# Split biases stored to device memory as 128 rows of 512 bytes instead of 124, in an eight-core recommendation kernel

## Chip, cores and metric

One Trainium2 chip, eight cores, each with 128 of the 1,024 samples and all of the weights. The metric is the device time of the slowest core in microseconds, the median of several runs.

## Reference

```python
x0 = jnp.concatenate([u, it, num_vec, cat_vec], axis=-1)   # D = 41 * 64 = 2624
x = x0
for i in range(4):
    x = x0 * (x @ Wc[i] + bc[i]) + x                       # Wc: 2624 x 2624, fp32
h = jax.nn.relu(x0 @ W0 + b0)                              # 1024 wide
for i in range(3):
    h = jax.nn.relu(h @ Wh[i] + bh[i])
return jax.nn.sigmoid(jnp.concatenate([x, h], axis=-1) @ Wf + bf)
```

## The kernel before

Each core streams the weights (134 MB) through seven buffers `raw`, in the order of `TILES`, most of them as tiles of 128 rows of 10.5 KB; a buffer is loaded again when TensorE has done with the tile seven places earlier. ScalarE rounds a tile to a head `w_hi`, VectorE subtracts for the rest `w_lo`, and TensorE multiplies heads and rests of weights and samples, three products for each tile. The biases come in with the small inputs as a 128x128 tile whose first 124 rows hold values; they are split in the same way into `bias_hi` and `bias_lo`. SyncE, which issues every weight load, stores both to device memory (`bias_parts`) ahead of the load of tile 12, and ahead of later tiles reads parts of them back as rows of `fw_dense`, `fw_cross` and `rows`, which TensorE multiplies to add the biases. All of these transfers are issued on the same queue as the weight loads. GpSimd gathers 28 embedding columns by indirect transfers during the first 55 us.

Of the kernel before, what the change touches and what calls it, by code (L numbers as in the profile page):

```python
# [5 lines left out]
P = 128  # L6
# [141 lines left out]
BIAS_ROW0, _row = {}, 0  # L148
for _name, _n in (("M", 8), ("L0", 21), ("L3", 21), ("L1", 21), ("L2", 21), ("H", 24), ("wf", 8)):
    BIAS_ROW0[_name] = _row  # L150
    _row += _n
N_BIAS_ROWS = _row
L1_AT, L2_AT, H_AT = 0, 32, 64
N_HB = 8
HB = {"H0a": 0, "H0b": 1, "H1a": 2, "H1b": 3, "H2a": 4, "H2b": 5, "wf": 6}
# [73 lines left out]
def build(nc, stream, table, small_in, fold, out):  # L229
    f32, f32r, i32 = mybir.dt.float32, mybir.dt.float32r, mybir.dt.int32  # L230
    ALU, ACT = mybir.AluOpType, mybir.ActivationFunctionType
    bias_dram = nc.dram_tensor("bias_parts", (2, N_BIAS_ROWS * P), f32, kind="Internal").ap()
    n_up = len(LOOKED_UP)

    with ExitStack() as ctx:
# [77 lines left out]
        def _(sp):  # L313
            sp.dma_start(small[:], small_in).then_inc(s_small, 16)
            for i, (ph, t) in enumerate(TILES):
                if i == SP_BIAS_OUT:
                    sp.wait_ge(s_bias_split, 2)
                    for part_no, b in enumerate((bias_hi, bias_lo)):
                        sp.dma_start(bias_dram[part_no].rearrange("(p c) -> p c", c=P),
                                     b[0:N_BIAS_ROWS].bitcast(f32)).then_inc(s_bias_out, 16)  # L320
                if i == SP_FW_BIAS:
# [55 lines left out]
        def _(act):  # L377
# [32 lines left out]
            for i, (ph, t) in enumerate(TILES):  # L410
                at = (ph.name, t)
                if at == BIAS_HEADS:
                    nc.scalar.copy(bias_hi[0:N_BIAS_ROWS], bias[0:N_BIAS_ROWS]).then_inc(s_bias_split, 1)
                if at == V_SPLIT:
# [40 lines left out]
        def _(dve):  # L455
# [66 lines left out]
            for i, (ph, t) in enumerate(TILES):  # L522
                at = (ph.name, t)
                if at == BIAS_RESTS:
                    dve.wait_ge(s_bias_split, 1)
                    nc.vector.tensor_tensor(bias_lo[0:N_BIAS_ROWS], bias[0:N_BIAS_ROWS], bias_hi[0:N_BIAS_ROWS],
                                            ALU.subtract).then_inc(s_bias_split, 1)
# [393 lines left out]
```

## Time and profile before

| | |
|---|---|
| time, median of 3 runs | 419.89 us (lowest 419.18) |
| span of the profiled execution, slowest core | 418.4 us |
| spans of the eight cores | 413.1 to 418.4 us |
| busy: TensorE, VectorE, ScalarE | 383.2, 330.6, 273.7 us |
| share of the queue that carries the weight loads, of 16 DMA engines | 94.9% |
| moved | 135.46 MB, mean 324 GB/s |
| chain that ended last | TensorE 45%, DMA 38%, VectorE 9%, ScalarE 6% |

The span runs from the first to the last instruction of the slowest core. The DMA share counts the time of packets on the core's 16 DMA engines; the chain follows back from the last instruction what released each step.

### The profile page before, as it was taken

The page shows a single profiled execution, that of the slowest core. Times are in us where ns is not written, and L with a number is a line of the kernel's source. Part 1 is how long each engine was busy: PE and PEld are TensorE (multiplying, and loading weights), DVE is VectorE, ACT ScalarE, POOL GpSimd, SP SyncE. Part 2 cuts the span into 40 slices and gives each one's busy share as a digit, 9 for nine tenths or more (in the row PEclk, how much of TensorE's full clock was granted, in tenths as well). Part 3 has the DMA queues.
Part 4 walks back from the last instruction along what each step waited for, and adds up shares of the span by engine and source line. Part 5 has one row for each costly group of instructions (what it writes and reads, how often), then busy time and mean ns, then how long its engine had stood idle before and what let it go on. Part 6 is the DMA issues. An engine that isn't in the chain of part 4 may idle for free.

```text
span 418.4 us, 4549 instructions; the slowest of 8 cores (413.1 to 418.4 us)
## 1 busy us (share of the span) xinstructions
PE 383.2 (92%) x1806; PEld 320.8 (77%) x1806; DVE 330.6 (79%) x241; ACT 273.7 (65%) x227; POOL 50.5 (12%) x37
## 2 busy tenths in 40 slices
PE   0887689999999999999998999999999998899997
PEld 0565377978878998998886998988986766688776
DVE  1568767778687986878988797788869888899795
ACT  3566457565565875768866675866858776766673
POOL 3888820000000000001110000200000000000000
PEclk9989679999999999999999999999999999999999
DMA  7999999999999999999999999999999999999980
GB/s 228 326 322 310 263 344 344 338 345 340 338 348 345 344 333 334 344 342 336 336 341 348 346 334 339 336 338 348 320 320 345 339 352 332 339 339 348 322 289 16
DMA packets 17855, 135.46 MB, mean 324 GB/s; under 512 B 2357, under 2 KB 2758, under 8 KB 5158
## 3 DMA queue, kind: packets, MB, share of 16 engines
q1 hardware_dynamic: 16910, 134.19, 94.9%
q0 software_dynamic: 896, 0.92, 1.4%
q8 instruction: 15, 0.25, 0.2%
q10 hardware_dynamic: 28, 0.05, 0.0%
q14 instruction: 6, 0.05, 0.0%
HBM read 135.03 MB, written 0.13 MB: 323 GB/s over the span
## 4 chain that ended last, share of the span: by engine, by line
PE 45%; DMA 38%; DVE 9%; ACT 6%; issue 1%; SPq 0%; ACTq 0%; DVEq 0%
PE ps L642 43%; DMA raw<-stream 38%; DVE w_lo L563 7%; ACT w_hi L449 6%; PE ps L593 1%; DVE x L491 1%; PE ps L600 1%; DVE xT_hi L480 1%; ACT wfh L396 0%; PE ps L764 0%; ACT f_blocks L380 0%; PE ps L697 0%; PE ps L614 0%; ACT x0T_hi L402 0%; DVE x L508 0%
## 5 line engine op out<-in xcount | busy, mean ns | idle before, releaser
L563 DVE TENSOR_TENSOR w_lo<-raw,w_hi 128x2624 fp32r<-128x2624 f32 (+9 forms) x150 | 291.0, 1973 | 75.8 <-ACT w_hi L449 75.6
L449 ACT CAST w_hi<-raw 128x2624 fp32r<-128x2624 f32 (+9 forms) x150 | 242.3, 1645 | 102.1 <-DMA raw<-stream 98.4
L642 PE MATMUL ps<-w_hi,xT_hi 128*128 128x438 f32 (+3 forms) x252 | 59.3, 369 | 1.7 <-ACT w_hi L449 1.7
L642 PE MATMUL ps<-w_lo,xT_hi 128*128 128x438 f32 (+3 forms) x252 | 58.3, 364 | 1.0 <-DVE w_lo L563 0.9
L642 PE MATMUL ps<-w_hi,x0T_hi 128*128 128x512 f32 (+4 forms) x194 | 57.7, 375 | 1.0 <-ACT w_hi L449 0.9
L642 PE MATMUL ps<-w_hi,xT_lo 128*128 128x438 f32 (+3 forms) x252 | 57.4, 361 | 0.0
L642 PE MATMUL ps<-w_hi,x0T_lo 128*128 128x512 f32 (+4 forms) x194 | 56.3, 367 | 0.0
L642 PE MATMUL ps<-w_lo,x0T_hi 128*128 128x512 f32 (+4 forms) x194 | 51.2, 376 | 2.9 <-DVE w_lo L563 2.8
L642 PEld LDWEIGHTS ps<-w_lo,xT_hi 128*128 128x128 f32 (+1 forms) x252 | 45.8, 188 | 5.8 <-DVE w_lo L563 3.2
L642 PEld LDWEIGHTS ps<-w_hi,xT_hi 128*128 128x128 f32 (+1 forms) x252 | 45.0, 189 | 6.5 <-issue 4.0
L642 PEld LDWEIGHTS ps<-w_hi,xT_lo 128*128 128x128 f32 (+1 forms) x252 | 46.4, 188 | 2.7
L642 PE MATMUL ps<-w_hi,f_blocks 128*128 128x512 f32 (+6 forms) x98 | 28.7, 431 | 16.2 <-ACT w_hi L449 14.7
L351 POOL DMA_INDIRECT x<-table,idx_ok x28 | 41.9, 1497 | 13.1 <-issue 7.3
L642 PEld LDWEIGHTS ps<-w_lo,x0T_hi 128*128 128x128 f32 x194 | 34.2, 189 | 11.3 <-DVE w_lo L563 7.7
L642 PEld LDWEIGHTS ps<-w_hi,x0T_hi 128*128 128x128 f32 x194 | 36.3, 191 | 8.1 <-issue 3.4
L642 PEld LDWEIGHTS ps<-w_hi,x0T_lo 128*128 128x128 f32 x194 | 36.1, 189 | 4.5
L642 PE MATMUL ps<-w_lo,f_blocks 128*128 128x512 f32 (+6 forms) x98 | 29.2, 435 | 9.2 <-DVE w_lo L563 9.0
L642 PEld LDWEIGHTS ps<-w_hi,f_blocks 128*128 128x128 f32 (+1 forms) x98 | 18.2, 216 | 23.2 <-issue 20.9
L642 PEld LDWEIGHTS ps<-w_lo,f_blocks 128*128 128x128 f32 (+1 forms) x98 | 18.2, 217 | 17.1 <-DVE w_lo L563 15.4
L365 POOL TENSOR_TENSOR wfh<-x0T_hi,x0T_lo 128x512 f32<-128x512 f32 (+1 forms) x4 | 5.9, 1476 | 150.8 <-ACT h L425 111.3
L642 PE MATMUL ps<-w_hi,hT_hi 128*128 128x512 f32 x48 | 19.7, 410 | 0.0
L402 ACT CAST xT_hi<-ps 128x512 fp32r<-128x512 f32 (+1 forms) x12 | 6.4, 534 | 19.8 <-PE ps L593 19.8
(73 smaller groups left out, 182.6 us busy)
## 6 DMA issues: line engine op xcount, KB each, us to landing
raw<-stream SPq DMA_DIRECT2D x60, 1312.0 KB, 17.9
raw<-stream SPq DMA_DIRECT2D x29, 1024.0 KB, 16.4
raw<-stream SPq DMA_DIRECT2D x6, 1313.0 KB, 18.7
raw<-stream SPq DMA_DIRECT2D x4, 1280.0 KB
raw<-stream SPq DMA_DIRECT2D x4, 512.0 KB, 15.2
raw<-stream SPq DMA_DIRECT2D x3, 656.0 KB
raw<-stream SPq DMA_DIRECT2D x2, 867.0 KB, 12.8
raw<-stream SPq DMA_DIRECT2D x2, 704.0 KB
```

What stands on the lines that cost most here:

```text
L351: nc.gpsimd.indirect_dma_start(out=x0[:, at:at + EMB], out_offset=None, in_=table, in_offset=bass.IndirectOffsetOnAxis(ap=idx_ok[:, j:j + ...
L365: nc.gpsimd.tensor_tensor(y_tmp[:, 0:(b - a) * P], heads, rests, ALU.add).then_inc(s_y_sum, 1)
L402: nc.scalar.copy(st_hi[stationary(kind)][:, a:b, :].rearrange("p t c -> p (t c)"), z).then_inc(s_head[kind], 1)
L449: nc.scalar.copy(slot(w_hi, i, a, b), slot(raw, i, a, b)).then_inc(s_hi, 1)
L480: nc.vector.tensor_tensor(kept[block2], z[block2], kept[block2], ALU.subtract).then_inc(s_fw, 1)
L491: nc.vector.scalar_tensor_tensor(x[:, a:b], z, 1.0, x0[:, a:b], ALU.add, ALU.mult).then_inc(s_x, 1)
L563: nc.vector.tensor_tensor(slot(w_lo, i, a, b), slot(raw, i, a, b), slot(w_hi, i, a, b), ALU.subtract).then_inc(s_lo, 1)
L593: mm = nc.tensor.transpose(ps[:, TURN_BANK, j * P:(j + 1) * P], src[:, col:col + P], ident)
L600: return nc.tensor.matmul(ps[:, ph.bank0 + c, 0:w], sel[k, mark, :], rows[k, 0:w], start=start, stop=False, skip_group_check=not start)
L642: return nc.tensor.matmul(ps[:, ph.bank0 + c, 0:n], st[where, pos, :], moving[where, a:a + n], start=start, stop=stop, skip_group_check=ph ...
```

## The change

`N_BIAS_ROWS` becomes 128. The split of the biases then covers 128 partitions, the store moves all 128 rows of each tile (64 KB instead of 62 KB), and the internal tensor `bias_parts` has 2 x 16,384 elements instead of 2 x 15,872. The four rows added are zeros. Where each bias lies and what is read back stay as they were.

```diff
@@ -149,7 +149,7 @@
 for _name, _n in (("M", 8), ("L0", 21), ("L3", 21), ("L1", 21), ("L2", 21), ("H", 24), ("wf", 8)):
     BIAS_ROW0[_name] = _row
     _row += _n
-N_BIAS_ROWS = _row
+N_BIAS_ROWS = P
 L1_AT, L2_AT, H_AT = 0, 32, 64
```

The lines that use it:

```python
bias_dram = nc.dram_tensor("bias_parts", (2, N_BIAS_ROWS * P), f32, kind="Internal").ap()
...
sp.dma_start(bias_dram[part_no].rearrange("(p c) -> p c", c=P),
             b[0:N_BIAS_ROWS].bitcast(f32)).then_inc(s_bias_out, 16)
...
nc.scalar.copy(bias_hi[0:N_BIAS_ROWS], bias[0:N_BIAS_ROWS]).then_inc(s_bias_split, 1)
...
nc.vector.tensor_tensor(bias_lo[0:N_BIAS_ROWS], bias[0:N_BIAS_ROWS], bias_hi[0:N_BIAS_ROWS],
                        ALU.subtract).then_inc(s_bias_split, 1)
```

## Rows read from the trace of the kernel before

**Rows 1.** Stretches: start:end us, length, busy per engine, TensorE clock, DMA share, GB/s.

```profile
46.00:48.00 2.00, 1.81 (x5) 0.97 (x4) 1.97 (x3) 0.57 (x1) 1.99 (x1) 0.50 1.09 342
48.00:50.00 2.00, 2.00 (x6) 0.81 (x4) 2.00 (x5) 1.33 (x1) 1.46 (x3) 0.50 1.09 140
50.00:52.00 2.00, 0.80 (x4) 0.29 (x2) 1.97 (x3) 0.00 (x0) 1.73 (x2) 0.50 0.94 233
...
58.00:62.00 4.00, 4.00 (x21) 3.61 (x20) 3.25 (x4) 2.38 (x1) 0.00 (x0) 0.97 1.03 344
```

**Rows 2.** Timeline: start, us, engine, line, operation, idle before it.

```profile
35.28 0.42 SPq L319 DMA_DIRECT2D bias_parts<-bias_hi  x1
35.75 0.42 SPq L319 DMA_DIRECT2D bias_parts<-bias_lo  x1
...
53.75 2.38 ACT L449 CAST w_hi<-raw 128x2624 fp32r<-128x2624 f32 x1 [4.42 <-DMA raw<-stream]
```

**Rows 3.** Chain that ended last, in order of time: start, us, what.

```profile
17.44 41.16 DMA raw<-stream x2
```

## Prediction
> Where the change acts, the weight stream bounds the kernel. The chain that ended last runs through stream loads for 41.16 us from 17.44 on [rows 3], and the DMA engines are busy for about the whole time at some 340 GB/s [rows 1]. The change removes no work: the split of the biases covers four more partitions, and each store grows from 62 to 64 KB. It changes how the stores are cut into rows, and so perhaps how evenly they fall on the DMA engines.
>
> The two stores are issued at 35.28 and 35.75 us [rows 2] behind loads already queued; a load takes some 18 us to land, so they should run at about 48 to 52 us. There the rate falls to 140 and 233 GB/s with the engines still busy, against 344 GB/s a little later, and ScalarE then waits 4.42 us for a weight tile [rows 1, 2]. The bytes missing in that dip, (344 - 140 + 344 - 233) x 2 us = 630 KB, are worth 1.8 us of stream. The new stores, 131 KB at 344 GB/s, need 0.4 us, so an even spread could give back up to about 1.4 us, most of which should reach the end, since loads stay on the chain. Against this, gathers and a TensorE at half clock share the stretch, so part of the dip may be theirs. I take the gain as a little over 1 us of 419.89.
>
> The Trainium skill, "DMA: Bandwidth & Descriptors", section "Why a DMA increments its semaphore by 16 and not by 1", says that a transfer uses the largest number up to 16 of engines that divides its slowest dimension: 4 for 124 rows and 16 for 128; no row here shows it.
>
> The strongest way to a slower end is that small packets on every engine delay every load, where now only some are held up; a dip twice as deep would cost another 1.8 us and end at 421.7 us.
>
> I predict 418.6 us, 80% range 416.0 to 420.6; faster by over 2%: 0.02, within 2%: 0.965, slower by over 2%: 0.015.

## Result

The changed kernel is a little slower, not faster.

| | before | changed |
|---|---|---|
| time, median of 22 runs each | 419.19 us | 420.51 us |
| ratio, with its 95% interval | | 1.003 (1.0018 to 1.0042) |
| the same on one other chip (11 runs of the changed kernel, most with a slowed pair of cores) | | 1.008 (1.0025 to 1.0134) |
| mean core span on that chip | 419.01 +- 0.10 us | 420.38 +- 0.19 us |
| span of the profiled execution, slowest core | 418.4 us | 418.6 us |
| mean of its eight core spans | 415.5 us | 415.4 us |

"Mean core span", here and below, is the mean over the pairs of cores 0 and 1, 2 and 3, 4 and 5, 6 and 7 whose granted clock stayed above 0.955 in a run, since in many executions other pairs ran at 0.93 or less and took longer; the figure behind +- is the standard error over the pairs. It uses the undisturbed pairs of every run, and so tells a few tenths of a microsecond apart where single times scatter by 1 us. Chips differ: the kernel before had 413.2, 415.3, 415.4 and 419.0 us on the four chips of the experiments, so each kernel is compared with the kernel before on its own chip.

The two profiled executions do not show the 1.3 us: on the mean of eight cores the changed kernel's is no longer than that of before, while its 85 undisturbed pairs have a mean of 416.3 us. So the difference is not read from their spans, and a rate from one profile is a hint, not a price. What the change did to the stores is in the page; first the line of before, then that of after:

```profile
DMA packets 17855, 135.46 MB, mean 324 GB/s; under 512 B 2357, under 2 KB 2758, under 8 KB 5158
```

```profile
DMA packets 17887, 135.47 MB, mean 324 GB/s; under 512 B 2381, under 2 KB 2790, under 8 KB 5190
```

There are 32 packets more: 8 are the added rows of 512 bytes, and 24 are packets of 4 bytes. On cores whose landings are recorded in full the semaphore of the stores counts up 10 times before and 32 times after. Of the ten on core 0, two come at 36.7 and 37.5 us, right behind the issues, and eight from 47.9 us on, when the rows move: four for each store. The 32 are 16 for each, so 12 more engines for each of two stores, which are the 24 packets of 4 bytes. So the 124 rows lay on four engines, 31 on each, and the 128 rows lie on all 16, 8 on each. The Trainium skill, "DMA: Bandwidth & Descriptors", section "Why a DMA increments its semaphore by 16 and not by 1", has the rule that gives just this, the largest number up to 16 that divides the slowest dimension; the packets and landings here agree with it.

The stretch of [rows 1] on the changed kernel's slowest core, core 2, and then on core 3, in the same columns:

```profile
48.00:50.00 2.00, 0.95 (x4) 0.42 (x3) 1.97 (x2) 1.96 (x2) 2.00 (x1) 1.00 1.16 336
50.00:52.00 2.00, 1.63 (x6) 0.86 (x6) 2.00 (x4) 0.26 (x1) 1.70 (x2) 1.00 1.06 122
52.00:54.00 2.00, 0.00 (x0) 0.00 (x0) 1.97 (x5) 2.00 (x1) 1.39 (x3) 1.00 0.82 261
62.00:90.00 28.00, 27.80 (x142) 25.63 (x141) 21.26 (x9) 17.69 (x10) 0.00 (x0) 1.00 1.00 334
```

```profile
48.00:50.00 2.00, 2.00 (x6) 1.06 (x5) 2.00 (x5) 0.89 (x1) 1.46 (x3) 0.50 1.01 348
50.00:52.00 2.00, 0.80 (x4) 0.29 (x2) 1.97 (x4) 0.84 (x1) 1.73 (x2) 0.50 1.11 368
62.00:90.00 28.00, 28.00 (x146) 26.16 (x145) 23.03 (x11) 19.14 (x11) 0.00 (x0) 1.00 1.00 339
```

The dip of [rows 1] is still there, 122 GB/s from 50 to 52 us on core 2, and not on core 3. The other cores show the same in both kernels: from 48 to 54 us one core of each pair falls below 180 GB/s (before: cores 1, 3, 4 and 6; changed: 0, 2, 4 and 6), and its partner stays at 300 or more. Of the gathers' packets, which take 84 ns at the median, 9 to 15 on each stalled core take 1 to 3.6 us at that place, and at most one on each partner; the loads' packets there are slow too (before, from 48.5 to 50.5 us, 564 ns at the median on core 3 and 394 on core 2). The profile of a stretch gives packets, MB and share of the 16 engines' time by queue; `software_dynamic` is the queue of the gathers, `hardware_dynamic` that of the loads and stores. Before, from 48 to 54 us, on the stalled core 3 and then on its partner, core 2:

```profile
q1 hardware_dynamic: 350, 1.31, 74.5%
q0 software_dynamic: 86, 0.08, 24.9%
```

```profile
q1 hardware_dynamic: 405, 1.97, 94.2%
q0 software_dynamic: 89, 0.10, 6.6%
```

With about as many packets the gathers take four times the engines' time on the stalled core. In both kernels they take 25 to 34% of it on the stalled cores in this stretch and 6 to 9% on the partners, while all rows of the stores, 248 at 27 ns, would be 7% on either. The even spread gave nothing back here: from 48 to 54 us the eight cores move 289 GB/s on the mean in both kernels.

What differs between the two profiles lies behind it. From 62 to 90 us, with the DMA share at 1.00 on all cores, the kernel before moves 342 to 346 GB/s on its eight cores, the changed kernel 333 to 339. The same stretch of before, cores 2 and 3:

```profile
62.00:90.00 28.00, 28.00 (x146) 26.20 (x145) 23.58 (x11) 19.58 (x11) 0.00 (x0) 1.00 1.00 346
62.00:90.00 28.00, 27.17 (x134) 23.41 (x132) 20.55 (x9) 17.65 (x9) 0.00 (x0) 1.00 1.00 342
```

One more difference is in the timeline of SyncE. On core 0, first before, then changed, the load behind the stores:

```profile
36.66 0.68 SPq L319 DMA_DIRECT2D bias_parts<-bias_lo  x1
37.38 5.35 SPq L341 DMA_DIRECT2D raw<-stream  x1
```

```profile
36.62 0.65 SPq L319 DMA_DIRECT2D bias_parts<-bias_lo  x1
37.32 0.47 SPq L341 DMA_DIRECT2D raw<-stream  x1
```

Before, the issue of this load took 5.35 us; after, 0.47 us. The counterpart of [rows 2] on the changed kernel's core 2 has a wait of 1.79 us for a weight tile instead of 4.42, and the chain still runs through stream loads there, as in [rows 3]:

```profile
37.89 0.74 SPq L319 DMA_DIRECT2D bias_parts<-bias_hi  x1
38.67 0.65 SPq L319 DMA_DIRECT2D bias_parts<-bias_lo  x1
```

```profile
51.74 2.38 ACT L449 CAST w_hi<-raw 128x2624 fp32r<-128x2624 f32 x1 [1.79 <-DMA raw<-stream]
```

```profile
67.79 20.28 DMA raw<-stream
```

### The profile page after: what moved, and what is told of

It is laid out like the page before. It is cut to its first block, busy times and chain, and to the rows that moved or that the text cites. A ratio compares the mean times of both kernels' runs of the same rounds, so it can differ in the third digit from the quotient of the medians.

```text
span 418.6 us, 4549 instructions; the slowest of 8 cores (413.3 to 418.6 us)
## 1 busy us (share of the span) xinstructions
PE 381.2 (91%) x1806; PEld 321.6 (77%) x1806; DVE 330.7 (79%) x241; ACT 272.7 (65%) x227; POOL 54.5 (13%) x37
## 4 chain that ended last, share of the span: by engine, by line
PE 44%; DMA 34%; DVE 11%; ACT 8%; issue 2%; SPq 1%; ACTq 0%; DVEq 0%
PE ps L642 41%; DMA raw<-stream 34%; DVE w_lo L563 9%; ACT w_hi L449 6%; PE ps L593 1%; DVE xT_hi L480 1%; PE ps L600 1%; DVE x L491 1%; ACT xT_hi L387 1%; SPq L341 0%; DVE hT_lo L473 0%; ACT wfh L396 0%; PE ps L764 0%; ACT f_blocks L380 0%; ACT x0T_hi L402 0%
## 5 line engine op out<-in xcount | busy, mean ns | idle before, releaser
L642 PE MATMUL ps<-w_hi,xT_lo 128*128 128x438 f32 (+3 forms) x252 | 58.4, 366 | 0.0
L642 PEld LDWEIGHTS ps<-w_hi,xT_lo 128*128 128x128 f32 (+1 forms) x252 | 47.3, 192 | 2.8
L351 POOL DMA_INDIRECT x<-table,idx_ok x28 | 45.8, 1637 | 13.5 <-issue 8.2
L642 PE MATMUL ps<-w_hi,f_blocks 128*128 128x512 f32 (+6 forms) x98 | 27.1, 418 | 17.6 <-ACT w_hi L449 15.8
L642 PE MATMUL ps<-w_lo,f_blocks 128*128 128x512 f32 (+7 forms) x98 | 27.9, 423 | 10.6 <-DVE w_lo L563 10.5
```

The costliest lines, as they stand in the source:

```text
L351: nc.gpsimd.indirect_dma_start(out=x0[:, at:at + EMB], out_offset=None, in_=table, in_offset=bass.IndirectOffsetOnAxis(ap=idx_ok[:, j:j + ...
L642: return nc.tensor.matmul(ps[:, ph.bank0 + c, 0:n], st[where, pos, :], moving[where, a:a + n], start=start, stop=stop, skip_group_check=ph ...
```

## Experiments

All differences are of the mean core span, to the kernel before on the same chip; the changed kernel's own is +1.37 +- 0.22 us.

**124-row stores put back into the changed kernel.** Everything else is as changed.

```diff
-                        sp.dma_start(bias_dram[part_no].rearrange("(p c) -> p c", c=P),
-                                     b[0:N_BIAS_ROWS].bitcast(f32)).then_inc(s_bias_out, 16)
+                        sp.dma_start(bias_dram[part_no, 0:124 * P].rearrange("(p c) -> p c", c=P),
+                                     b[0:124].bitcast(f32)).then_inc(s_bias_out, 16)
```

> The changed kernel in all (tensor of 2 x 16,384 elements, split over 128 partitions), but each store again moves 124 rows. If the slower time of the changed kernel comes from how its 128-row stores are spread over the DMA engines (the page after has 32 packets more than before for 8 rows more, so 24 of the added packets are others than rows), this takes the time of before, about 419.2 us, ratio 0.999 to 1.001. If it comes from where the tensor's parts lie in device memory (a distance of 64 KB instead of 62 KB between the parts), it takes the time of after, about 420.5 us, ratio 1.002 to 1.004.

Measured: 415.31 +- 0.19 against 415.42 +- 0.14 us, -0.11 +- 0.23. From 62 to 90 us its eight cores move 342 to 347 GB/s, as before the change. Neither the size and place of the tensor nor the wider split costs anything; the whole difference lies in the two stores.

**Each 124-row store four times** (to four copies).

```diff
-                    for part_no, b in enumerate((bias_hi, bias_lo)):
+                    for copy in range(4):
+                        for part_no, b in enumerate((bias_hi, bias_lo)):
```

> The kernel before with each of the two 124-row stores issued four times, to four copies of the tensor. In the traces the rows of one engine follow each other at about 24 ns, so 62 rows on one of four engines take 1.5 us; fourfold 6 us on four engines. If stores that lie on few engines are the cheap ones because the rest of the stream goes on, the time is within 2 us of before (419 to 421). If each store costs the stream its share of the dip seen at 48 to 52 us (2 us), it takes 424 to 426 us.

**Each 128-row store four times**, the same edit to the changed kernel.

> The changed kernel with each of the two 128-row stores issued four times. If the spread is what costs the 1.3 us, the difference to the fourfold 124-row stores grows with the number of stores, to 4 to 5 us (about 424 us). If the spread costs nothing (the place in memory or something else does), the difference stays at 1.3 us or less.

Measured: 421.86 +- 0.20 us with 124 rows and 419.21 +- 0.34 us with 128 rows, +6.44 +- 0.25 and +3.79 +- 0.37. With many stores it is the four-engine form that is dearer, the reverse of the single pair. The 16-engine form is not free either: three more pairs cost 2.4 us more than the changed kernel's one, 0.8 us each. The stretches on core 0 of the kernel with fourfold 124-row stores say why:

```profile
50.00:52.00 2.00, 0.44 (x2) 0.19 (x2) 1.97 (x4) 1.18 (x1) 1.70 (x2) 1.00 0.39 104
52.00:54.00 2.00, 0.21 (x3) 0.17 (x2) 2.00 (x2) 1.20 (x1) 1.70 (x2) 0.56 0.25 76
```

A DMA share of 0.25 is four engines of 16. The other twelve have hardly anything to do, since the issue of loads is held back: SyncE's timeline on the same core has a store whose issue alone takes 7.34 us, and the next load goes out only at 52.8 us.

```profile
36.47 0.37 SPq L320 DMA_DIRECT2D bias_parts<-bias_lo  x1
36.89 7.34 SPq L320 DMA_DIRECT2D bias_parts<-bias_hi  x1
44.27 3.30 SPq L320 DMA_DIRECT2D bias_parts<-bias_lo  x1
```

This is what the cost of an uneven spread looks like; with one pair of stores it is not there. Behind the fourfold stores both forms have a lower rate than the kernel before, 327 and 330 GB/s on the mean from 62 to 90 us.

**The tensor filled early, from the inputs, without the stores.**

```diff
+            bias_in = small_in[0:N_BIAS_ROWS, SMALL_AT["bias"][0]:SMALL_AT["bias"][1]]
+            for part_no in range(2):
+                act.dma_start(bias_dram[part_no].rearrange("(p c) -> p c", c=P), bias_in).then_inc(s_bias_out, 16)
```

> The kernel before without its two stores in the stream: the tensor is filled instead from the small inputs at about 1 us, before the stream is at its rate, and both parts hold the unsplit biases, so they enter doubled and the output differs. In both traces one core of each pair (0 and 1, 2 and 3, and so on) falls for some 2 to 3 us to 81 to 190 GB/s between 48 and 54 us, where the stores run, and moves about 0.65 MB less by 62 us than its partner. If the stores cause that, no core shows it here and the time falls by 1.5 to 2 us, to 417.2 to 417.7 us. If something else at that place causes it (gathers, the half clock of TensorE), one core of each pair still shows it and the time is that of before, 419.2 us.

Measured: 416.04 +- 0.19 us, +0.62 +- 0.24. The run does not do what it was made for: its transfers land at 24 and 37 to 43 us instead of at the start, four engines each, so stores were moved by 10 to 25 us, not taken away. Cores 1, 2, 4 and 6, and less so 7, still slow down from 48 to 50 us, less than before (core 4, the lowest):

```profile
48.00:50.00 2.00, 1.97 (x6) 1.17 (x4) 1.59 (x1) 1.16 (x3) 1.70 (x2) 0.50 1.00 214
```

From 48 to 54 us the eight cores move 314 GB/s on the mean, against 289 in the kernel before. So the dip is there without the stores, and whether stores at that place deepen it, whatever their spread, is open from one profile each.

**The changed kernel again, and with the loads behind the stores held back.**

```diff
                 if i >= RAW:
-                    sp.wait_ge(s_pe, pe_after(i - RAW))
+                    sp.wait_ge(s_pe, pe_after(RAW if SP_BIAS_OUT <= i < 2 * RAW else i - RAW))
```

> The changed kernel itself, timed on the same chip as the next one and as the kernel before, so that the spans of its undisturbed cores can be set beside theirs. With the stores of 124 rows put back into the changed kernel the mean span of undisturbed cores was 415.3 us, and 415.4 us for the kernel before; the 20 undisturbed runs of the changed kernel have a mean of 416.3 us. If the 128-row stores cost the time, this is 0.7 to 1.2 us above the kernel before here too; if the 0.9 us was a matter of the chips, it is within 0.3 us of it.

> The changed kernel, but the two loads behind the stores (tiles 12 and 13) wait until TensorE has done tile 7, as tile 14 does. In the trace of before these loads were issued late: their issue instructions took 5.35 and 3.43 us on one core, 8.48 and 2.98 us on another, behind the stores of 124 rows, and on the mean of eight cores they were out at 43.7 and 46.7 us; in the trace of after at 38.0 and 41.0 us. If the early loads (a fuller queue from 38 to 48 us) are what costs the changed kernel its time, this is at the level of before, 0.7 to 1.2 us under the changed kernel. If the stores cost it because all 16 engines stop for them, the hold changes nothing or makes it slower, and it stays within 0.3 us of the changed kernel or above.

Measured on one chip: before 419.01 +- 0.10, changed 420.38 +- 0.19, held 420.35 +- 0.14 us. On the mean of eight cores the held loads go out at 44.8 and 45.5 us, close to the 43.7 and 46.7 us of before, and nothing comes back. The ratio of times to the kernel before is 1.0049 (0.9977 to 1.0121). From 62 to 90 us the held kernel moves 332 to 334 GB/s and the changed one on this chip 331 to 336; the kernel before was not profiled there. A later issue of the loads alone does not bring the time back.

**Both kinds of store in the changed kernel.**

```diff
+                    for part_no, b in enumerate((bias_hi, bias_lo)):
+                        sp.dma_start(spare[part_no].rearrange("(p c) -> p c", c=P),
+                                     b[0:124].bitcast(f32)).then_inc(s_bias_out, 16)
```

> The changed kernel, and right behind its two 128-row stores the same tiles' first 124 rows stored once more to a spare tensor that nothing reads: more work, and again four engines that get 62 rows each on top. On one chip the mean span of undisturbed cores was 419.0 us for the kernel before and 420.4 us for the changed kernel. Theory A, the stores of 128 rows cost 1.4 us because every one of the 16 engines stops for them: this is at least as slow as the changed kernel, 1.4 us or more above the kernel before on its chip. Theory B, what made the kernel before faster is that four engines fall 1.5 us behind the other twelve and so read the stream out of step from then on: this is faster than the changed kernel, within 0.5 us of the kernel before.

**The kernel before with 36 store packets instead of 248.**

```diff
+                        for p0, p1, w in ((0, 16, 896), (16, 18, 768)):
+                            at = p0 * 896
+                            sp.dma_start(bias_dram[part_no, at:at + (p1 - p0) * w].rearrange("(p c) -> p c", c=w),
+                                         blocks[p0:p1, 0:w]).then_inc(s_bias_out, 16)
```

> The kernel before, with as many bytes stored from another tile as 16 rows of 3,584 bytes and 2 rows of 3,072 for each part, 36 packets instead of 248; what is stored are weights of the numeric features, so the biases read back are replaced and the output differs. Theory A: with one packet for each engine and store the engines hardly stop, and the time is at or below that of the kernel before. Theory B: no group of engines falls behind, so it is as slow as the changed kernel, 0.7 to 1.4 us above the kernel before.

Measured on one chip: before 415.31 +- 0.12, both kinds 415.74 +- 0.23 (+0.43 +- 0.26), few packets 416.39 +- 0.10 us (+1.08 +- 0.16, and 1.0 to 1.2 on each of the four pairs of cores alone). The slowest core does not show the latter: its ratio to before is 0.9999 (0.9963 to 1.0036). Both speak against theory A: with twice the store packets the changed kernel loses less, with few of them the kernel before gets slower. But the few packets come in four transfers instead of two, and the larger two still put one packet on each of 16 engines. A core with few store packets, cores 5 and then 4, in the columns of [rows 1]:

```profile
50.00:52.00 2.00, 2.00 (x6) 0.95 (x4) 2.00 (x5) 0.32 (x1) 1.46 (x3) 0.50 1.02 137
52.00:54.00 2.00, 0.80 (x4) 0.28 (x2) 1.97 (x4) 0.00 (x0) 1.73 (x2) 0.50 0.90 259
62.00:90.00 28.00, 27.66 (x141) 25.07 (x140) 21.45 (x9) 17.98 (x10) 0.00 (x0) 1.00 1.00 337
```

```profile
62.00:90.00 28.00, 28.00 (x146) 26.16 (x145) 23.82 (x10) 19.48 (x11) 0.00 (x0) 1.00 1.00 336
```

The dip of 137 GB/s is there without the row stores, with 26 to 35% of the engines' time from 48 to 54 us on gathers on the stalled cores and 4 to 7% on the partners, and behind it the stream runs at the changed kernel's rate; all eight cores have 333 to 337 GB/s from 62 to 90 us. With both kinds of store they have 331 to 345, 339 on the mean.

**Four engines put behind by reads.**

```diff
+                    for k, spare in enumerate((bias, y_plain[:, 0, :])):
+                        sp.dma_start(spare[0:124], stream[k * 124 * P:(k + 1) * 124 * P].rearrange("(p c) -> p c", c=P)
+                                     ).then_inc(s_bias_out, 16)
```

> The changed kernel, and behind its two 128-row stores two small reads, each of 124 rows of 512 bytes of the weights into tiles that are not needed at that time; nothing uses them. As the store of before, 124 rows should fall on four engines. With the 124-row stores added to the changed kernel the mean span of undisturbed cores was 0.4 us above the kernel before on its chip, with almost no store packets 1.1 us above, and the changed kernel 1.4 us above. Theory B (four engines put behind the other twelve make the stream behind them faster, whatever put them there): 0 to 0.7 us above the kernel before, and 339 to 342 GB/s from 62 to 90 us, as in the kernel before. Theory C (it is the writing of 124 rows, not the engines out of step): 1.1 us or more above the kernel before, and about 334 GB/s from 62 to 90 us, as in the changed kernel.

Measured: 414.54 +- 0.30 against 413.17 +- 0.29 us on its chip, +1.37 +- 0.42 from six and seven pairs alone, and 339 to 347 GB/s from 62 to 90 us. The kernel before has 342 to 346 GB/s there, not the 339 to 342 of the expectation, and that on another chip: this one is the fastest of the four, and the kernel before was not profiled on it. So the rate cannot be judged, the time is what theory C wanted, and the reads have a cost of their own in it. This one settles nothing.

## Why the prediction was wrong

**What was right.** The weight stream bounds this stretch, the change spreads the stores over the DMA engines evenly, and the effect is far below 2%. That the measured 420.5 us is near the forecast 418.6 us is no merit of the forecast: a gain of a little over 1 us was expected, and the change cost 1.3 us. The doubt that part of the dip in the stream might belong to the gathers was the right one, but it got no size.

**The step that failed: the dip was put down to the unevenly spread stores.** The prediction saw the stream fall to 140 GB/s where the stores run, took that as the price of their uneven spread, and booked up to 1.4 us of it as a gain. The dip is another thing. It stands on one core of each pair of neighbours and not on its partner, in the kernel before (102 to 148 GB/s) as in the changed kernel (122 to 175), and it is there with the stores cut from 248 packets to 36 (68 to 196). What fills the engines in it are the gathers: from 48 to 54 us they take 25 to 34% of the DMA engines' time on the stalled cores of both kernels and 6 to 9% on the partners, the rows of the stores some 7% on either. In this stretch the eight cores move 289 GB/s on the mean before and after, so the even spread gave nothing back there. Two things could have been seen before: both cores of a pair ran the same stores at the same place, and only one of them slowed down; and the DMA share in the dip was 1.09, so all engines were at work, where a wait for a few overloaded ones leaves the rest idle, as at a share of 0.25 when each store was issued four times.

**The second miss: the sign of the four-engine stores.** The stores of 124 rows used four engines, those of 128 rows use 16 (24 of the 32 added packets are the final ones of 12 more engines for each of two stores). The forecast counted the four-engine form as a cost only. Its way to a slower end, that small packets on every engine delay every load, would have the kernel slower by the 16-engine stores themselves; that is at most a part of it. Measured, the kernel with a single pair of four-engine stores is the faster one:

| kernel | mean span of the undisturbed pairs of cores, against before on the same chip |
|---|---|
| changed: stores on 16 engines | +1.37 +- 0.22 us |
| changed, with the stores of 124 rows put back alone | -0.11 +- 0.23 us |
| changed, with stores of 124 rows added to its own | +0.43 +- 0.26 us |
| before, with 36 store packets in place of 248 | +1.08 +- 0.16 us |
| changed, with the loads behind the stores held back as before | +1.34 +- 0.17 us |

**The main cause.** The changed kernel is slower because its two stores went from four engines each to 16: with the stores of 124 rows put back alone, and all else as changed, the difference of 1.37 us to the kernel before is gone (-0.11 +- 0.23). Two runs say that most of it is the missing four-engine stores, and not the price of the 16-engine ones: as many bytes of another tile in 36 packets, without four-engine stores, cost 1.1 us too (on the mean of cores; the slowest core's time does not show it), and adding four-engine stores to the changed kernel takes 0.9 +- 0.3 us off it (1.37 - 0.43, on two chips) although it then stores twice. How it divides is not shown, since 16-engine stores have a price as well: three further pairs of them cost 0.8 us each, of which, as an estimate, 0.4 us is the time of their 131 KB at 340 GB/s, which stores of 124 rows need too.

In the profiles the stream behind the stores goes with this: from 62 to 90 us the cores move 342 to 346 GB/s before and 342 to 347 with the 124-row stores put back, but 333 to 339 in the changed kernel and 333 to 337 with few packets, all at a DMA share of 1.00. By the means, 343.5 and 336.4 GB/s, this stretch would be worth 28 x (1 - 336.4 / 343.5) = 0.6 us. That it is where the time is lost is not shown: the profiled execution of the changed kernel has this rate and a mean core span no longer than that of before (415.4 and 415.5 us).

**What is ruled out.** The tensor's size and its place (putting back the 124-row stores alone restores the time), and the earlier issue of the loads by itself: before, a load behind the stores took 5.35 us to issue and now takes 0.47, but holding the loads back by a wait changed nothing.

**What stays open.** Why the kernel is faster with four-engine stores, and the stream behind them. At about 24 ns for each row the 62 rows put four engines 1.5 us behind the other twelve; whether a stream out of step runs faster for that is not shown. Putting four engines behind with reads instead did not give the time (+1.37 +- 0.42 us), and its rate of 339 to 347 GB/s is from a chip on which the kernel before is 2 us faster and was not profiled. Nor is it shown why the gathers' packets take 1 to 3.6 us instead of 84 ns on one core of each pair at 48 to 54 us. Where the rest of the 1.4 us is lost was not located.

**The direction can turn with the amount.** With each store issued four times the four-engine form cost 6.4 us and the 16-engine form 3.8 us. In the former the DMA share fell to 0.25, four engines of 16, at 76 GB/s, and the next load was issued only at 52.8 us: that is what a stall by uneven stores looks like, and the single stores showed nothing of it. Behind them the stream was not faster: 327 GB/s on the mean from 62 to 90 us.

The Trainium skill, "DMA: Bandwidth & Descriptors", section "Rules for kernel authors", advises for the use of all 16 engines to put a dimension outermost whose size is a multiple of 16. For the fourfold stores the runs agree with it (3.8 against 6.4 us); for this single pair the same step made the kernel 0.3% slower, and the measurement decides.

## What to carry to other kernels

Before a dip in the stream is booked to a transfer that happens to run there, look at the other cores, which run the same transfer: if some show no dip, the transfer alone is not its cause. A DMA share says which kind of stall it is: 0.25 with a low rate is a few engines working and the rest without work, near 1.00 with a low rate, as in the dip here, is packets that take long, and then the shares by queue say whose they are; an even spread mends only the first. For small transfers in a saturated stream count the engines by the packets below 512 bytes and the landings, and do not take the sign of the effect for granted: here it was 0.3% for one pair of stores and turned with four pairs, and only the mean over many cores told the runs apart.

## What the runs showed of the hardware

- A pair of stores of 124 rows, 62 KB on four engines each, left this kernel 1.4 us faster than 128 rows on 16 engines and 1.1 us faster than 36 packets, and the stream behind it had 343.5 against 336.4 GB/s from 62 to 90 us in one profile each. Why is open, and with four such pairs it is not so.
- One of two neighbouring cores stalls for about 2 us at 48 to 54 us, down to 68 GB/s, with gather packets of 1 to 3.6 us; from 48 to 54 us the gathers take 25 to 35% of the DMA engines' time there and 4 to 9% on the partner. Which one it is differs from kernel to kernel.
- Rows that pile up on four engines hold back the issue of whatever comes next on the queue: 5.1 to 8.5 us on the eight cores for one load behind two stores of 124 rows, against 0.3 to 0.7 us behind two of 128 rows, and 7.34 us for the third of eight stores of 124 rows.
